# Reordering transposes, exponentials and one copy around the last down products of a two-layer attention block

**Profile.** One profiled execution on the slowest core, in us unless ns is written; L12 is line 12 of the kernel. 1 busy time (PEld: TensorE's weight loads), 2 busy tenths in 40 slices (PEclk: granted clock), 3 DMA queues, 4 the chain that ended last, 5 costly groups with the idle time before them and its releaser, 6 DMA issues. The chain is left out here.

```text
span 125.5 us, 2910 instructions; the slowest of 8 cores (124.3 to 125.5 us)
## 1 busy us (share of the span) xinstructions
PE 115.7 (92%) x1008; PEld 98.3 (78%) x1008; DVE 77.5 (62%) x315; ACT 69.6 (55%) x200; POOL 29.2 (23%) x52
## 2 busy tenths in 40 slices
PE   7699999999899988999999999999999898989841
PEld 7688777877779758799999989998998766767520
DVE  6647697999989793700131247407606657879972
ACT  6556276899969936002003500050689488999750
POOL 8719960000021062000014002440000032052320
PEclk9999999999999997799999999999999999999996
DMA  4897788834674766999992000000000000000002
GB/s 105 113 320 269 148 229 189 238 83 105 139 220 122 193 209 158 298 289 328 316 291 93 5 0 0 0 3 5 0 0 0 0 5 0 3 3 0 5 0 84
DMA packets 8891, 14.32 MB, mean 114 GB/s; under 512 B 2220, under 2 KB 4652, under 8 KB 8748
## 3 DMA queue, kind: packets, MB, share of 16 engines
q1 hardware_dynamic: 8540, 13.68, 40.2%
q10 hardware_dynamic: 336, 0.45, 1.3%
HBM read 11.24 MB, written 2.87 MB: 112 GB/s over the span
## 5 line engine op out<-in xcount | busy, mean ns | idle before, releaser
L643 ACT ACTIVATE rel<-sm,mx 128x256 f32<-128x256 f32 (+1 forms) x48 | 24.4, 551 | 5.2 <-DVE mx L798 5.1
L499 POOL TENSOR_TENSOR rs<-rs,minus_half 128x1 f32<-128x1 f32 x10 | 5.9, 590 | 55.2 <-DVE rs L718 55.0
L798 DVE CUSTOM_DVE_ANT_0 sm<-PS,rel 128x256 f32<-128x256 f32 x32 | 17.9, 622 | 0.9 <-issue 0.9
L950 PE MATMUL PS<-w,w_mem 128*128 128x128 f32 x128 | 15.7, 278 | 0.0
L950 PE MATMUL PS<-rel,w_mem 128*128 128x128 f32 x128 | 15.6, 278 | 0.0
L950 PEld LDWEIGHTS PS<-w,w_mem 128*128 128x128 f32 x128 | 14.9, 192 | 0.2
L950 PEld LDWEIGHTS PS<-rel,w_mem 128*128 128x128 f32 x128 | 14.9, 192 | 0.1
L586 ACT ACTIVATE wt<-PS 128x512 f32<-128x512 f32 (+1 forms) x21 | 11.4, 562 | 5.1 <-PE PS L1076 5.0
L1076 PE MATMUL PS<-const_mem,rel 128*128 128x128 f32 x80 | 12.8, 289 | 1.2 <-ACT rel L643 0.7
L798 DVE CUSTOM_DVE_ANT_0 sm<-PS,mask_add 128x256 f32<-128x256 f32 (+1 forms) x32 | 9.6, 353 | 5.5 <-issue 5.5
L1076 PEld LDWEIGHTS PS<-const_mem,rel 128*128 128x128 f32 x80 | 9.6, 164 | 3.1 <-ACT rel L643 1.3
(11 more groups left out here) (175 smaller groups left out, 215.7 us busy)
## 6 DMA issues: line engine op xcount, KB each, us to landing
w_mem<-in_w SPq DMA_DIRECT2D x16, 256.0 KB, 4.8
wf_mem<-in_wf SPq DMA_DIRECT2D x1, 1024.0 KB, 10.3
band<-w_scr SPq DMA_DIRECT2D x4, 192.0 KB, 3.1
late_mem<-in_late SPq DMA_DIRECT2D x1, 768.0 KB, 13.9
rel<-e_scr SPq DMA_DIRECT2D x4, 158.0 KB, 3.9
w_scr<-w SPq DMA_DIRECT2D x8, 79.0 KB, 1.9
w_scr<-rel SPq DMA_DIRECT2D x8, 79.0 KB, 2.2
e_scr<-v SPq DMA_DIRECT2D x2, 256.0 KB, 6.0
```

Of the source, the lines that this page charges most:

```text
L499: Gp.tensor_tensor(rs[:, n:n + 1], rs[:, n:n + 1], minus_half[:, :], ALU.pow).then_inc(rs_ready, 1)
L643: ins = A.activation(dst, sm[:, n % S_RING, i, 0:nk], ACT.Exp, bias=mx[:, a, h:h + 1], scale=-1.0, accum_out=sums[:, a, h:h + 1])
L798: ins = V.tensor_tensor_reduce(out=sm[:, n % S_RING, i, 0:nk], in0=bank(n % S_RING)[:, i * S:i * S + nk], in1=added, scale=1.0, scalar=3.0 ...
L950: ins = TE.matmul(dst, lhsT, rhs, start=i == 0, stop=i == len(pairs) - 1, **kw)
```

**Starting point.**

| what | value |
|---|---|
| time, median of 3 runs | 127.46 us (127.33 to 127.53) |
| profiled execution's own time | 127.24 us |
| its span on the slowest core (core 2) | 125.5 us |
| spans of the 8 cores | 124.3 to 125.5 us |
| PE busy | 115.7 us, 92% |
| DVE busy | 77.5 us, 62% |
| ACT busy | 69.6 us, 55% |
| POOL busy | 29.2 us, 23% |
| granted TensorE clock, core 2 | 0.978 |

**Task.**

```python
x = x + L0_xattn(layernorm(x), ctx, ctx, ...)        # 16 heads, relative positions
x = x + L0_ffn(layernorm(x), ...)                    # router over 4 experts, gelu, down product, layer norm
x = x + L1_xattn(layernorm(x), ctx, ctx, mask, ...)  # 16 heads, causal
x = x + L1_ffn(layernorm(x), weight)                 # ternary weight, quantised activations

# inside L0_ffn
h = gelu(einsum('th,ehi->tei', x, W1) + b1)
intermediate = einsum('te,tei->ti', onehot, h)
y = layer_norm(intermediate @ Wo + bo + x, gamma, beta)

# inside L1_xattn
scores = einsum('bhqd,bhkd->bhqk', q, k) / sqrt(dk)  # causal
attn = softmax(scores)
out = einsum('bhqk,bhkd->bhqd', attn, v)
```

**Patch.** Only the orders of steps differ; no instruction is added or removed.

```diff
@@ PE_ORDER
-    ... scores 19, down 2, down 3, probs_T 17, probs_T 18, probs_T 19, inverse 4, scores 22, weigh 4,
-    probs_T 20, l1_in 1, l1_q 1, probs_T 21, probs_T 22, scores 24, ...
+    ... scores 19, down 2, probs_T 17, down 3, probs_T 18, probs_T 19, inverse 4, scores 22, weigh 4,
+    probs_T 20, probs_T 21, l1_in 1, l1_q 1, probs_T 22, scores 24, ...
@@ DVE_ORDER
-    scores 21, sums 4, ffn_out 1, l1_stats 1, l1_in 1, inverse 4, scores 22, scores 23, l1_q 1, ...
+    scores 21, sums 4, ffn_out 1, l1_stats 1, inverse 4, l1_in 1, scores 22, scores 23, l1_q 1, ...
@@ ACT_ORDER
-    gelu 3, scores 19, probs_T 17, probs_T 18, probs_T 19, scores 20, scores 21, l1_in 1, probs_T 20, scores 22, ...
+    gelu 3, scores 19, probs_T 17, scores 20, probs_T 18, scores 21, probs_T 19, probs_T 20, l1_in 1, scores 22, ...
```

More of the change, by code:

```diff
@@ L124 @@
     band_T 1, up 2, rel_v 1, up 3, out0 1, up 4, up 5, ffn_in 1, up 6, up 7, router 1, down 0, experts 1, down 1, up 8, up 9, up 10, l1_in 0, up 11, l1_q 0,
-    up 12, scores 16, up 13, up 14, up 15, probs_T 16, scores 19, down 2, down 3, probs_T 17, probs_T 18, probs_T 19, inverse 4, scores 22, weigh 4,
-    probs_T 20, l1_in 1, l1_q 1, probs_T 21, probs_T 22, scores 24, scores 25, probs_T 23, scores 27, inverse 5, probs_T 24, weigh 5, scores 29, probs_T 25,
+    up 12, scores 16, up 13, up 14, up 15, probs_T 16, scores 19, down 2, probs_T 17, down 3, probs_T 18, probs_T 19, inverse 4, scores 22, weigh 4,
+    probs_T 20, probs_T 21, l1_in 1, l1_q 1, probs_T 22, scores 24, scores 25, probs_T 23, scores 27, inverse 5, probs_T 24, weigh 5, scores 29, probs_T 25,
     probs_T 26, probs_T 27, out1 0, inverse 6, probs_T 28, weigh 6, probs_T 29, probs_T 30, probs_T 31, inverse 7, weigh 7, out1 1, bit_T 0, bit 0, bit_T 1,
@@ L134 @@
     out0 1, ffn_stats 1, ffn_in 1, router 1, experts 1, ffn_out 0, l1_stats 0, l1_in 0, l1_q 0, scores 16, scores 17, scores 18, scores 19, scores 20,
-    scores 21, sums 4, ffn_out 1, l1_stats 1, l1_in 1, inverse 4, scores 22, scores 23, l1_q 1, sums 5, scores 24, scores 25, probs_T 23, unload 4,
+    scores 21, sums 4, ffn_out 1, l1_stats 1, inverse 4, l1_in 1, scores 22, scores 23, l1_q 1, sums 5, scores 24, scores 25, probs_T 23, unload 4,
     inverse 5, scores 26, scores 27, scores 28, unload 5, probs_T 24, probs_T 25, scores 29, probs_T 26, scores 30, sums 6, scores 31, inverse 6,
@@ L143 @@
     ffn_in 0, probs_T 13, probs_T 14, probs_T 15, band_T 1, ffn_in 1, gelu 0, gelu 1, l1_in 0, scores 16, scores 17, scores 18, gelu 2, probs_T 16,
-    gelu 3, scores 19, probs_T 17, probs_T 18, probs_T 19, scores 20, scores 21, l1_in 1, probs_T 20, scores 22, scores 23, probs_T 21, probs_T 22,
+    gelu 3, scores 19, probs_T 17, scores 20, probs_T 18, scores 21, probs_T 19, probs_T 20, l1_in 1, scores 22, scores 23, probs_T 21, probs_T 22,
     scores 24, scores 25, scores 26, scores 27, scores 28, probs_T 27, scores 29, scores 30, scores 31, probs_T 30, probs_T 31
```

**Estimate beforehand.** The prediction took the kernel to be bound, where the change acts, by a chain beginning at the last down product. Its terms, +0.5 - 0.16 - 0.05, gave about +0.3 us, so 127.8 us, range 127.4 to 128.1 us.

**Effect.** The edit hardly moved the run time (+0.46%).

| what | before | after |
|---|---|---|
| median of 21 runs, us | 127.5 | 128.1 |
| ratio after to before | | 1.0046 (95% interval 1.0027 to 1.0065) |
| the same in us | | +0.59 (0.34 to 0.83) |
| profiled execution's own time, us | 127.24 | 127.24 |
| its span on the slowest core, us | 125.5 (core 2) | 125.4 (core 3) |

The ratio leaves out the slow runs (4 of the 21 after), which took over 1.5% longer than the kernel's fastest run or had half of the cores clearly longer at a lower clock.

What follows compares the result with a forecast made beforehand.

Steps and rivals of the forecast that it cites:

- The chain that bounds the stage: From the last down product through VectorE's normed second tile, its transposes and the queries to step 24's scores: at most 0.1 us slack.
- The size of the delay: Step 17's transposes ahead of the last down product on TensorE: two such steps take 1.04 us, one delays it about 0.5 us.
- Step 21 ahead of the second tile: Step 21's transposes, moved ahead of the second tile's on TensorE, only fill the wait opened by the late down product.
- What would be swallowed: TensorE's 0.16 us wait ahead of step 23's transposes absorbs part of the delay, leaving 0.35 us at the inverse VectorE copies.
- 0.05 us further on: From the inverse's copy to the end, VectorE and TensorE hand over work with hardly a gap; 0.05 us taken as absorbed.
- The exponentials taken earlier: Steps 20 and 21 on ScalarE: save a wait ahead of step 19's transposes, but what follows waits for the normed tile anyway.
- The inverse's copy: On VectorE, it fills 0.67 us spent waiting for GpSimd and gives the chain nothing.
- The rival, that ScalarE paces the end and the late chain catches up: ScalarE paces the last ten microseconds, its step 23 work moving about 0.1 us; earlier exponentials keep TensorE fuller: 127.3 us.

**Why the kernel got slower, and where the prediction held.**

The main cause: putting the transposes of one attention step between the last two down products makes the last one 0.44 us late. In the traces the last product of the kernel starts 0.44 us later too, and the kernel takes 0.59 us more (0.34 to 0.83). All shifts here are counted on each core from an anchor, the start of the scores of steps 19 to 21, which stand just ahead of the down products. With that single move made alone in the kernel before, the scores of step 24 shift by 0.45 us; with two steps there, by 0.87 us; in the changed kernel with only step 21's transposes put back, the shift stays 0.45 us.

The forecast was 127.8 us, +0.3 us, in a range of 127.4 to 128.1 us. The direction and the main path were right. The median of 128.1 us stands at the upper end of that range, and the loss is about twice the forecast. That the time still fell into the range is partly luck, as the terms subtracted from the delay were worth nothing.

**The chain that bounds the stage.** The prediction said that a chain from the last down product over VectorE's normalisation, the second tile's transposes, the queries and their spreading to the scores of step 24 has at most 0.1 us of slack. That was right. From the down product's first reader to those scores it takes 7.70 us before and 7.70 us after. Where only step 21's transposes were moved, the second tile's transposes came 0.28 us later and the scores of step 24 0.23 us later, so 0.05 us was taken up.

**The size of the delay.** It was put at 0.5 us, half of the 1.04 us of two steps' transposes. Start to start, between neighbours on TensorE, one step takes 0.44 us (96.08 to 96.52) and two take 0.87 us. The 1.04 us is the length of a group in the profile, up to the modelled end of its last matmul; the next group starts before that. The Trainium skill says so in "TensorE: Matmul & The Clock Gate", section "Step-by-step: what each phase is for": the drain of one matmul overlaps the fill of the next. The trace agrees in its starts: a group shown with 0.60 us is followed 0.44 us after its start. This term was 0.06 us too large.

**Step 21 ahead of the second tile.** The prediction said that it only fills the wait which the late down product opens. Right, and two runs show it: with the late product and without this move TensorE waits 0.41 us at that place and nothing is gained; with the move and the product on time it costs 0.23 us. That second cost is hidden behind the late product, and does not add to it.

**What would be swallowed.** This is the step that failed. The prediction subtracted 0.16 us for TensorE's wait ahead of step 23's transposes, and 0.05 us further on. The 0.16 us did vanish, yet nothing was won: the shift is 0.44 us at the scores of step 24, at the inverse that VectorE copies behind them and at the last product. The path there doesn't run through that wait. It runs through VectorE, which starts the mask pass of step 24 0.75 us after TensorE starts its scores, in the kernel before (107.38 against 106.62, to within 0.01) and in the changed one (106.90 against 106.15). The mask pass frees the bank that the scores of step 27 need, and that of step 25 the bank for step 28. TensorE's weight loads (PEld) for the scores of steps 27 and 28 show the wait for VectorE in both kernels. Before, core 2, with the mask pass and the inverse:

```profile
107.38 0.28 DVE L798 CUSTOM_DVE_ANT_0 sm<-PS,mask_add 128x128 f32<-128x128 f32 x1
108.07 0.82 PEld L1040 LDWEIGHTS PS<-k,w 32*128 32x128 f32 x8 [0.17 <-DVE mx L798]
109.01 0.33 PE L1103 MATMUL PS<-const_mem,inv 128*128 128x128 f32 x1
```

After, core 3:

```profile
107.46 0.95 PEld L1040 LDWEIGHTS PS<-k,w 32*128 32x128 f32 x8 [0.24 <-DVE mx L798]
108.53 0.33 PE L1103 MATMUL PS<-const_mem,inv 128*128 128x128 f32 x1
```

The mask passes came 0.44 us later, and so did the end of these scores. From the start of step 23's transposes to the inverse behind step 28's scores TensorE takes 109.01 - 107.51 = 1.50 us before and 108.53 - 106.81 = 1.72 us after. Those 0.22 us give back what the vanished wait and the shorter gap ahead of step 23's transposes (0.89 us before, 0.66 us after) had saved. A run bears this out: with step 17's transposes moved alone, the 0.16 us wait is still there, and the shift is 0.45 us all the same. So the sum is 0.44 us and not 0.3 us; the measured interval begins just above 0.3 us.

**The two other edits.** The exponentials taken earlier gave the end nothing, as the prediction said: with ScalarE's old order and step 17 moved, the shift is 0.45 us, and with the new order (and step 21's transposes in their old place) 0.45 us too. They did not save the wait that the prediction named, though. Before, TensorE waits 0.34 us for a ScalarE copy ahead of step 19's transposes; after, it waits 0.34 us for one right behind them, ahead of the inverse, and with step 17 moved alone under ScalarE's old order it does so as well. ScalarE is ready with its copies at 106.89 in the changed kernel and then waits 0.55 us for VectorE. The inverse's copy moved into VectorE's wait for GpSimd, from 0.67 us of idle time to 0.47 us; the normed tile still starts 4.20 us after the reader.

**The rival, that ScalarE paces the end and the late chain catches up.** The late chain didn't catch up: the shift is 0.44 us at step 24 and 0.44 us at the last product. ScalarE is busy almost without a gap there, but its input comes from VectorE, and that from TensorE; before the change the two paths into the mask pass of step 24, over the queries and over the exponentials of step 23, ended at the same moment. After it, ScalarE is done with step 23 as early as before (12.66 us after the anchor, against 12.70 us), VectorE then sits idle for 0.37 us until the scores of step 24 are there, and the end is 0.44 us late: the path over the queries alone sets it. That a delay on ScalarE's path would cost as much is likely from these rows, but no run shows it.

**The rest of the measured time.** Its middle, 0.59 us, is above the 0.44 us of the traces, though the interval holds both. The core spans on record stand nearer to the traces: the median core's span, averaged over runs, is 124.74 us before (30 runs) and 125.21 us after (17 runs), +0.47 us. With step 17 moved alone it is +0.37 us, with step 21 moved alone +0.24 us, with step 21's transposes put back in the changed kernel +0.50 us, and with two steps ahead of the down product +0.84 us. The time is that of the slowest core, and a part of the rest may be TensorE's clock. In every core's trace the granted clock falls from 1.00 to 0.50 (2.4 to 1.2 GHz) near the end, after a stretch in which TensorE often waited for VectorE (busy for 1.77 of the 3.00 us from 118 to 121 us in the changed kernel, core 3). Where it falls before the last product, that product is shown with 0.61 us instead of 0.39 us, and VectorE's last pass starts 0.65 us instead of 0.43 us after the product's start. That is so on two of the eight cores before, on four after, on three with step 17 moved alone, on one with step 21 moved alone, on four with step 21's transposes put back, and on seven with two steps ahead. Here are two stretches around the last product, before (core 2) and after (core 3): length, busy time of PE, PEld, DVE, ACT and POOL, granted clock, DMA share and GB/s:

```profile
122.40:122.80 0.40, 0.39 (x2) 0.11 (x2) 0.33 (x1) 0.00 (x0) 0.00 (x0) 1.00 0.00 0
121.90:122.50 0.60, 0.57 (x2) 0.13 (x2) 0.37 (x1) 0.00 (x0) 0.00 (x0) 0.50 0.00 0
```

What stays open: whether the later end makes this more frequent, as eight cores of one execution each can't tell, and how much of the 0.59 us beyond 0.44 us is more than spread.

**What to carry to other kernels.**

When filler work is put in front of an operation, look first at who reads that operation: if its reader heads a chain without slack, the filler's time is added at the end (here 0.44 us for one step and 0.87 us for two), however well it fills the engine. A short wait that disappears from one engine is a gain only if the other engines' inputs didn't move as well; follow the next two hand-overs before subtracting it. And compare two traces from an event just ahead of the change, as whole spans varied by more than the effect.

**What the runs showed that had not been expected.**

From the anchor to the scores of step 24 the hand-overs between the engines repeat to within 0.02 us over the eight cores of a kernel, while the cores reach the anchor up to 1.4 us apart (92.66 to 94.09 in the trace before). The two late ones are those whose granted clock had fallen once around 50 us (a mean of 0.57 from 48 to 52 us on core 2, against 1.00 on core 3). So a shift of 0.44 us was plain in a single profiled execution of each kernel, where 12 timed runs of the single move left an interval of 0.9999 to 1.0055.

The four 128x128 float32 transposes of a step took 0.44 us start to start, about 0.11 us each, in this stage.
